# Decoder layer on one core: a shared key spread, gate logits in the output product, batches of four, experts woven from step 39

**Trace summary.** How to read it: one execution, slowest core, us unless ns; L and a number is a source line. 1 busy time by engine, 2 the same in 40 slices (tenths; PEclk the granted TensorE clock), 3 DMA queues, 4 the chain that set the end, 5 groups by cost and what they waited for, 6 DMA issues and landing times.

```text
span 591.1 us, 17434 instructions
## 1 busy us (share of the span) xinstructions
PE 496.9 (84%) x5258; PEld 389.3 (66%) x5258; DVE 481.1 (81%) x1710; ACT 433.7 (73%) x1290; POOL 437.8 (74%) x446
## 2 busy tenths in 40 slices
PE   5679888888888886999999999853888979999861
PEld 3456666666666673777776777653778879988720
DVE  3779999999999768688899889975798768999612
ACT  3899999999999764888988777622666646668704
POOL 6688898989889575166667788888777776788722
PEclk9889999999999888999999999975999999999987
DMA  2256666574562221111111111113233232723152
GB/s 76 97 193 229 229 234 234 204 202 121 150 195 54 62 56 54 42 43 42 42 43 32 51 36 42 48 51 94 71 79 88 72 88 67 223 72 95 50 178 71
DMA packets 71503, 60.69 MB, mean 103 GB/s; under 512 B 21592, under 2 KB 64758, under 8 KB 69110
## 3 DMA queue, kind: packets, MB, share of 16 engines
q1 hardware_dynamic: 66230, 50.03, 28.0%
q0 software_dynamic: 4608, 8.50, 4.3%
q10 hardware_dynamic: 576, 1.05, 0.6%
HBM read 28.50 MB, written 32.08 MB: 102 GB/s over the span
## 4 chain that ended last, share of the span: by engine, by line
POOL 22%; issue 22%; PE 21%; DVE 16%; ACT 12%; DMA 4%; SPq 1%; DVEq 0%; POOLq 0%; ACTq 0%
POOL l_keys L1066 8%; ACT l_weights L394 8%; POOL disp_dram L817 6%; POOL l_rs L1061 4%; PE ps L1473 3%; PE ps L348 3%; PE ps L1493 3%; PE ps L325 2%; PE ps L337 2%; POOL y_dram L1627 2%; POOL l_W1l L1074 2%; DVE a_ms L527 2%; DMA l_blk<-disp_dram 1%; DVE ps L509 1%; PE ps L320 1%
## 5 line engine op out<-in xcount | busy, mean ns | idle before, releaser
L1627 POOL DMA_INDIRECT y_dram<-l_keys,l_blk x80 | 83.6, 1045 | 26.6 <-issue 21.9
L394 ACT ACTIVATE l_weights<-ps,a_nb,a_rinv 128x64 f32<-128x64 f32 x256 | 99.7, 412 | 3.6 <-DVE a_nb L517 2.0
L817 POOL DMA_INDIRECT disp_dram<-l_R,x_pos x64 | 64.3, 1005 | 17.6 <-issue 17.0
L1066 POOL TENSOR_TENSOR l_keys<-x_kT,l_table 128x1024 f32<-128x1024 f32 x32 | 61.3, 1919 | 8.1 <-PE ps L882 8.1
L483 POOL TENSOR_TENSOR a_rinv<-a_ms,a_halfneg 128x10 f32<-128x10 f32 (+1 forms) x32 | 62.0, 1937 | 1.9 <-DVE a_ms L527 1.0
L394 ACT ACTIVATION_READ_ACCUMULATOR l_weights<-ps,a_nb,a_rinv 128x1 f32 x256 | 54.4, 212 | 0.0
L1134 DVE TENSOR_REDUCE x_mx<-ps 128x16 f32<-128x1024 f32 x32 | 39.1, 1223 | 17.3 <-PE ps L882 17.1
L1493 PE MATMUL ps<-l_table,l_keys 128*128 x320 | 44.0, 280 | 7.4 <-ACT l_keys L1578 7.1
L355 PE MATMUL ps<-l_R,l_shifted 128*128 128x512 f32 x64 | 37.5, 670 | 15.0 <-DVE l_R L523 11.4
L449 POOL TENSOR_TENSOR l_R<-l_weights,a_pa 128x512 f32<-128x512 f32 x32 | 33.3, 1042 | 21.9 <-DVE a_pc L611 21.9
L1565 ACT ACTIVATE l_keys<-ps,l_blk 128x128 f32<-128x128 f32 x80 | 25.1, 364 | 32.7 <-PE ps L1493 32.2
(11 more groups left out here) (235 smaller groups left out, 1646.1 us busy)
## 6 DMA issues: line engine op xcount, KB each, us to landing
disp_dram<-l_R SPq DMA_DIRECT2D x16, 1048.0 KB, 4.3
l_blk<-disp_dram SPq DMA_DIRECT2D x80, 65.5 KB, 2.0
l_shifted<-in_xT SPq DMA_DIRECT2D x32, 64.0 KB, 2.0
l_R<-in_x SPq DMA_DIRECT2D x32, 64.0 KB, 1.9
l_W1h<-v_dram SPq DMA_DIRECT2D x64, 32.0 KB, 2.5
x_dram<-a_xo SPq DMA_DIRECT2D x32, 64.0 KB, 1.9
l_W1l<-in_w SPq DMA_DIRECT2D x4, 512.0 KB
x_xa<-x_dram SPq DMA_DIRECT2D x32, 64.0 KB, 1.8
```

Source lines behind the costliest of these rows:

```text
L394: last = nc.scalar.activation(E[:, e.u4, g, :], ps_Sh[:, g % 2, g // 2, 0:D], ACT.Exp, bias=nb[:, e.u2, g:g + 1], scale=rinv[:, e.u4, g:g ...
L817: nc.gpsimd.indirect_dma_start(out=disp[:, :], out_offset=bass.IndirectOffsetOnAxis(ap=pos[:, B, k_, j:j + 1], axis=0), in_=R[:, t, k_, :] ...
L1066: G.tensor_tensor(KB[:, c.t % 3, :, :, :], kT[:, c.u4, :].rearrange("p (b k) -> p b k", b=2).unsqueeze(2).to_broadcast([P, 2, 8, T]), hm[: ...
L1627: G_.indirect_dma_start(out=Y[:, :], out_offset=bass.IndirectOffsetOnAxis(ap=blk[:, (2 * q + j) % NB, PLACE:PLACE + 1].bitcast(I32), axis= ...
```

**Starting point.**

- median of three runs: 596.45 us
- the profiled execution, its own time / span: 592.95 / 591.1 us
- TensorE matmul busy: 496.9 us (84%)
- VectorE busy: 481.1 us (81%)
- GpSimd busy: 437.8 us (74%)
- ScalarE busy: 433.7 us (73%)
- key spread L1066 on GpSimd: 32 of 1,919 ns
- row sends L817 on GpSimd: 64 of 1,005 ns
- pair stores L1627 on GpSimd: 80 of 1,045 ns

**Task.**

```
x = layernorm(x + own_attention(x))                   # 8 heads of 64, compressed, selected and windowed keys
x = layernorm(x + cross_attention(x, ctx))            # 16 heads of 8, 64 keys a sequence
  # q, k, v = split_heads(x@Wq+bq), split_heads(ctx@Wk+bk), split_heads(ctx@Wv+bv)
  # x + (softmax(q k^T / sqrt(8)) v) @ Wo + bo
t = rmsnorm(x) * norm_scale
logits = t @ gate_w + gate_b                          # 8 experts
top_v, top_i = top_k(logits, 2);  probs = softmax(top_v)
y = sum over the two chosen experts of probs * (swiglu(t @ w1 + b1) @ w2 + b2)
x = layernorm(x + (x + y))
```

**Change tried.** GpSimd spreads only heads' columns 0 to 3 of each group; columns 4 to 7 are copied by eight small transfers a tile on SyncE's queue, into tiles whose other places VectorE has set to zero. The gate's logits come out of the output product as eight more columns, so the turn of the normalised row, its copy and the gate's product go away; a product of the input row with the gate weights is added. Ranking goes in eight batches of four, two steps sooner. Pairs start at step 39; from there the turned sums and the output product lie in another bank. The bias's split into bfloat16 parts goes from VectorE to ScalarE, and some gate constants are made in the first nine steps.

```diff
-WEAVE = 44
+WEAVE = 39
+GATED = P + 8
-    BATCHES = ((0, 8), (8, 8), (16, 4), (20, 4), (24, 4), (28, 4))
+    BATCHES = tuple((t, 4) for t in range(0, tiles, 4))
     for step in range(tiles + LAG):
-        placed_rows = 2 * sum(n for t, n in BATCHES if step >= t + n + 18)
-        some = min(placed_rows - sent, 2 if step < tiles + 3 else 3) if step < tiles + 10 else 0
+        placed_rows = 2 * sum(n for t, n in BATCHES if step >= t + n + 16)
+        some = min(placed_rows - sent, 2 if step < tiles + 4 else 1) if step < tiles + 10 else 0
...
+    ps_oT_late, ps_y_late = ps[:, 7, 0:P], ps[:, 7, 512 - GATED:512]
...
# SyncE
+            if v.live:
+                if v.t == 0:
+                    sp.wait_ge(later.cleared, 10)
+                v.wait(sp, k_ready)
+                v.free(sp, scored, 3)
+                for g in range(2):
+                    for c in range(HALF, 8):
+                        s = slice(T * g + D * c, T * g + D * c + D)
+                        sp.dma_start(KB[s, v.t % 3, :, c, :], kT[s, v.u4, :].rearrange("p (b k) -> p b k", b=2)
+                                     ).then_inc(keys_in[v.t % 3], 16)
...
# TensorE
-                nc.tensor.matmul(ps_y, later.onesb[0:72, :], bo[:, :], start=True, stop=False, skip_group_check=True)
+                nc.tensor.matmul(ps_y[:, 0:P], later.onesb[0:72, :], bo[:, :], start=True, stop=False,
+                                 skip_group_check=True)
+                nc.tensor.matmul(ps_y[:, P:GATED], x1T[:, k.t % 12, :], gw[:, :], start=False, stop=False,
+                                 skip_group_check=True)
                 nc.tensor.matmul(ps_y, oT[:, k.u2, :], wo[:, :], start=False, stop=True,
...
+                pe.wait_ge(*keys_landed(d.t))
...
-                nc.tensor.transpose(ps_oT, o_[:, h.u2, :], idf[:, :]).then_inc(o_turned, 1)
+                nc.tensor.transpose(turned_place(at), o_[:, h.u2, :], idf[:, :]).then_inc(o_turned, 1)
...
-            if m.live:
-                m.wait(pe, row_ready)
-                m.free(pe, tT_ready, 1)
-                nc.tensor.transpose(ps_t, R[:, m.t, 0, 0:P], idf[:, :]).then_inc(t_turned, 1)
...
-                nc.tensor.matmul(ps_lg, tT[:, o.u2, :], gw[:, :], start=True, stop=True).then_inc(logits, 1)
...
# ScalarE
-            if m.live:
-                m.wait(act, t_turned)
-                m.free(act, logits, 2)
-                nc.scalar.activation(tT[:, m.u2, :], ps_t, ACT.Copy).then_inc(tT_ready, 1)
+            for i, source in enumerate((bo_raw[:, :], bo_rest[:, 0, :], bo_rest[:, 1, :])):
+                if w.t == 2 + 2 * i:
...
+                    nc.scalar.activation(bo[32 * i:32 * i + 1, :], source[32 * i:32 * i + 1, :],
+                                         ACT.Copy).then_inc(bo_made, 1)
...
# GpSimd
                 G.tensor_tensor(
-                    KB[:, c.t % 3, :, :, :],
-                    kT[:, c.u4, :].rearrange("p (b k) -> p b k", b=2).unsqueeze(2).to_broadcast([P, 2, 8, T]),
-                    hm[:, :].unsqueeze(1).unsqueeze(3).to_broadcast([P, 2, 8, T]),
+                    KB[:, c.t % 3, :, 0:HALF, :],
+                    kT[:, c.u4, :].rearrange("p (b k) -> p b k", b=2).unsqueeze(2).to_broadcast([P, 2, HALF, T]),
+                    hm[:, 0:HALF].unsqueeze(1).unsqueeze(3).to_broadcast([P, 2, HALF, T]),
...
# VectorE
-            d, g, k, l, o, w, v, z, y = (Tile(at, m) for m in (5, 8, 10, 11, 14, 1, 2, 14, 18))
+            d, g, k, l, w, v, z, y = (Tile(at, m) for m in (5, 8, 10, 11, 1, 2, 12, 16))
...
+                V.scalar_tensor_tensor(lg[:, lB % 2, l.t - BATCHES[lB][0], :], r[:, l.u2, P:GATED],
+                                       later.rs[:, l.t, 1:2], later.gb[:, :], ALU.mult, ALU.add).then_inc(lg_kept, 1)
...
# GpSimd in the expert stage: before which pair's stores a late row is sent
-            return 0 if row < 48 else 1 + (row - 48) // 2 if row < 56 else row - 50
+            return 0 if row < 44 else 1 + 2 * (row - 44) // 3
```

More of the change, by code:

```diff
@@ L625 @@
     CHUNK = P * FILL
-    WIDTH = 5 * P + 8 + 6 + 6 * 8 + NB + P + 4 + 8 * 2 * P
+    WIDTH = 5 * P + 8 + 8 + 1 + 6 + 6 * 8 + NB + P + 4 + 8 * 2 * P
     def __init__(self, nc, ctx, ap):
@@ L637, in __init__ @@
         self.table = sb("table", [P, self.WIDTH])
-        (self.idf, self.wq, self.wk, self.wv, self.wo, self.hm, self.bqc, self.bkc, self.bvc, self.ns, self.ns_next, self.first, self.gw, self.gb,
+        (self.idf, self.wq, self.wk, self.wv, self.wo, self.hm, self.bo_col, self.bqc, self.bkc, self.bvc, self.ns, self.ns_next, self.first, self.gw, self.gb,
          self.rt, eoff0, eoff1, self.pick, self.blocks, self.upper, self.vscale, self.voff, w2) = columns(
-             self.table[:, :], P, P, P, P, P, 8, 1, 1, 1, 1, 1, 1, E, E, E, E, E, E, self.NB, P, 2, 2, E * 2 * P)
+             self.table[:, :], P, P, P, P, GATED, 8, 1, 1, 1, 1, 1, 1, 1, E, E, E, E, E, E, self.NB, P, 2, 2, E * 2 * P)
         self.eoff = (eoff0, eoff1)
@@ L677, in __init__ @@
         self.B_made = sem("B_made")
-        self.y_ready, self.tT_ready = sem("y_ready"), sem("tT_ready")
+        self.y_ready = sem("y_ready")
         part = -(-self.WIDTH // 4)
@@ L693, in cross_attention @@
     H, D, T = 16, 8, 64
-    U, LAG = 4, CROSS_LAG
+    U, LAG, SPREAD = 4, CROSS_LAG, 5
+    TALLY = tiles - 1
     weights_at = {8 + 2 * e: e for e in range(8)}
-    BATCHES = ((0, 8), (8, 8), (16, 4), (20, 4), (24, 4), (28, 4))
+    BATCHES = tuple((t, 4) for t in range(0, tiles, 4))
     last_of = {t + n - 1: i for i, (t, n) in enumerate(BATCHES)}
@@ L720, in cross_attention @@
     Bpart = sb("Bpart", [72, 2, P], BF16)
-    gw = sb("gw", [P, 8])
+    gates, gw, ones, woT = sb("gates", [P, 8]), sb("gw", [P, 8]), sb("ones", [P, P]), sb("woT", [P, P])
     upper = sb("upper", [P, P], BF16)
     R = later.R
-    tT = sb("tT", [P, 2, P])
     lg = sb("lg", [P, 2, 8, 8])
@@ L729, in cross_attention @@
     m1, m2, r1, r2 = (sb(k, [P, 8]) for k in ("m1", "m2", "r1", "r2"))
-    df, e2, d1, p1, p2 = (sb(k, [P, 8]) for k in ("df", "e2", "d1", "p1", "p2"))
+    df, e2, d1 = (sb(k, [P, 8]) for k in ("df", "e2", "d1"))
     oh = sb("oh", [P, 2, 2, 8, 8])
     ohs = sb("ohs", [P, 2, 8, 8], BF16)
-    cum = sb("cum", [P, len(BATCHES) + 2, 8], BF16)
+    cum, ones32 = sb("cum", [P, len(BATCHES) + 2, 8]), sb("ones32", [P, P])
     cred = sb("cred", [P, 8])
@@ L749, in cross_attention @@
     ct = sb("ct", [P, 8, P])
-    x1T = sb("x1T", [P, 2, P])
+    x1T = sb("x1T", [P, 12, P])
     kT = sb("kT", [P, 4, P])
@@ L760, in cross_attention @@
     oT = sb("oT", [P, 2, P])
-    xb = sb("xb", [P, 4, P])
-    r = sb("r", [P, 2, P])
+    xb = sb("xb", [P, 8, GATED])
+    r = sb("r", [P, 2, GATED])
     st = sb("st", [P, 6])
@@ L779, in cross_attention @@
     xa_in, ct_in = ([sem(f"{k}{i}") for i in range(4)] for k in ("xa_in", "ct_in"))
[L780 to L783, removed]
+    xb_in, xb_base = [sem(f"xb_in{i}") for i in range(4)] + later.x_in, [0] * 4 + [16 * tiles // 4] * 4
+    k_spread, HALF = sem("k_spread"), 4
+    keys_in = later.xT_in[0:3]
+    row_ready, gate_sums, lg_kept = (sem(k) for k in ("row_ready", "gate_sums", "lg_kept"))
     gap, gap_exp, chosen, counted, ranked, rank_read, placed = (
@@ L803, in step_of, with turned_place, output_place @@
         return at[0] * U + at[1]
+    def turned_place(at):
+        return ps_oT if step_of(at) < WEAVE else ps_oT_late
+    def output_place(at):
+        return ps_y if step_of(at) < WEAVE else ps_y_late
     def fourth(sems, t):
@@ L819, in send_row, with keys_landed, bank_free @@
             in_=R[:, t, k_, :], in_offset=None).then_inc(scattered[part_of(B)], 16)
+    def keys_landed(t):
+        return keys_in[t % 3], 16 * tiles // 4 + 16 * 2 * (8 - HALF) * (t // 3 + 1)
+    def bank_free(pe):
+        pe.wait_ge(y_added, WEAVE - 10)
+        pe.wait_ge(oT_ready, WEAVE - 9)
     def bank_read(pe, n):
         if n == 2:
-            pe.wait_ge(lg_kept, tiles)
-            pe.wait_ge(rank_read, len(BATCHES) - 1)
+            pe.wait_ge(rank_read, sum(t + 15 < WEAVE + 2 for t in last_of))
+            pe.wait_ge(oT_ready, tiles)
+            pe.wait_ge(y_added, tiles - 1)
+        if n == 3:
+            pe.wait_ge(y_added, tiles)
+        if n > 2 and WEAVE + n - 16 in last_of:
+            pe.wait_ge(rank_read, last_of[WEAVE + n - 16] + 1)
         if n == tiles + 17 - WEAVE:
-            pe.wait_ge(rank_read, len(BATCHES))
-        if n == tiles + 19 - WEAVE:
             pe.wait_ge(tally_read, 2)
-    later.bank_read = bank_read
+    later.bank_read, later.bank_free = bank_read, bank_free
     def sync(sp):
         def slot(at):
-            a, h = (Tile(at, n) for n in (0, 9))
+            a, h, v = (Tile(at, n) for n in (0, 9, SPREAD))
             if a.live:
@@ L845, in slot @@
             if h.live:
-                h.free(sp, y_added, 4)
-                sp.dma_start(xb[:, h.u4, :], x1[h.t * P:h.t * P + P, :]).then_inc(h.ring(xb_in), 16)
+                h.free(sp, y_added, 8)
```

(154 more changed lines are left out.)

36 lines of the change are left out of this document (9 added, 27 removed).

**After the run.** Run time went up by 13.0%.

The changed kernel takes 672.96 us (median of 10 runs, 666.93 to 679.73), the one before 597.07 us in the same set: a ratio of 1.130 (95% interval 1.124 to 1.136), 13% slower. Ratios are of executions in the faster of two states alone, while medians take in every execution, so that the two can differ by some tenths of a per cent.

What follows compares the result with a forecast made beforehand. TensorE was taken to bound steady cross-attention steps, GpSimd their last steps and late rows and stores; gains of 2 + 2 + 6 to 8, about 11 us off 596.45, gave 585 us, 576 to 597 in 8 of 10 cases.

Steps and rivals of the forecast that it cites:

- The forecast's sum: Whole kernel: 2 + 2 + 6 to 8, about 11 us off 596.45, thus 585 us.
- the strongest rival: Cross-attention steps: SyncE's queue takes 5.6 us a step, 32 steps lose 19 us, 609 us; slower by over 2%: 0.08.
- TensorE is the limit of a steady step: Steady cross-attention steps: TensorE busy 50.00 of 50 us, GpSimd only 31.98.
- the halved spread buys nothing there: Steady cross-attention steps: GpSimd's halved key spread gains nothing; the logits' move gains a tenth of a microsecond or two a step.
- row sends join the spread: Near cross-attention's end: with two or three row sends a step, GpSimd sets the step; sends from step 20 relieve it.
- gain of 2 us: Cross-attention steps: 2 us together from the logits' move and from rows sent from step 20 on.
- The gain of 2 us at the start: First steps: bias split (1.79 + 1.83 us) goes to ScalarE, VectorE gets a clearing of key tiles; 2 us net.
- The earlier pairs: Pairs from step 39: first pair at about 390, not 411.27; most of these 21 us do not reach the end.
- The late rows: GpSimd after its steps: two late rows fewer at 1.27 us each save 2.5 us.
- the end of the kernel hangs on GpSimd there: Kernel's end: GpSimd's late rows and stores; pair 13's stores move by 6 us at least, TensorE tied to them.

**Why the prediction was wrong.**

The prediction was 585 us, 11 us faster; the kernel became 76 us slower.

- **The main cause is SyncE's issue rate in the cross-attention steps.** Eight issues take 5.82 us and the three larger transfers of a step bring it to 7.34 us, where a step had taken 5.14 us. With four transfers a tile in place of eight the kernel took 609.4 us in place of 673.0, so 63.5 of the 75.9 us hang on the second four; with none, 616.7 us; with the eight transfers put alone into the kernel before, 662.3 us in one run.
- **The step that failed is the price of an issue.** The forecast's sum has no term for SyncE's queue. The queue came as the strongest rival, with the eight transfers at 2.7 to 4 us a step and, if it took 5.6 us a step, 609 us. The lower bound was taken from three small loads that took 1.00 us together; the upper one, 0.5 us an issue, rests on no row that it names. The trace after the change shows 0.69 us an issue and 0.73 with the gap, so 5.8 in place of 4, and 7.3 us a step in place of 5.6: 2.2 us above the step before, on each of 32 tiles, some 69 us, where step 34 did begin 67.8 us later. The form of the rival was right and its size was not.
- **The trace before held a dearer issue.** 64 loads from memory on the same queue, in own attention, took 0.61 us each in the median (the row gives shortest, median and longest in ns). At that price eight are 4.9 us, and with 1.5 us for the three larger ones the queue is above the step's 5 us:

```profile
L280 SPq DMA_DIRECT2D l_W1h<-v_dram x64: 585/607/1667, 23.8 to 207.3; - x64
```

- **A saving off the path was bought on a queue that became the path.** The prediction held that TensorE is the limit of a steady step and that the halved spread buys nothing there; GpSimd had 31.98 busy us of 50 before. The change took 0.8 us a step (1,919 to 1,124 ns) from an engine with room and put 5.8 on the queue. Later, where row sends join the spread, its size does count, as predicted: the 24 steps took 126.5 us with four transfers a tile and 131.6 us without transfers, with GpSimd's full spread.
- **The lower clock follows, it does not lead.** From 250 to 300 us the granted clock is 0.78 in the mean, where it was 1.00, and TensorE has gaps; with four transfers a tile it is 1.00 again in that window. This makes a product slower (770 ns for a score product, 629 before) but not the step, which the queue sets.
- **Where the rest lies.** The profiled execution with four transfers a tile is 16.5 us longer than the one before. Own attention, which the change leaves as it is, has 2.5 of them, already in its first tiles; the first cross-attention steps, up to step 10's key spread, are 0.9 shorter, the 24 steps that follow 3.1 longer, and the stretch from step 34's spread to the end 11.8 longer. With eight transfers the same four stretches are 4.4, 11.4, 52.1 and 9.5 us longer.
- **The steps had no gain of 2 us even without the full queue.** With four transfers a tile 24 steps took 5.27 us each by GpSimd's spreads (253.72 to 380.19 us), 0.13 more than before. The windows from 280 to 375 us, first before, then with four transfers a tile, show VectorE (third figure after the length) with more work, 86.77 and 89.95 of 95 us, and TensorE (first) with less:

```profile
280.00:375.00 95.00, 92.25 (x1254) 68.04 (x1250) 86.77 (x257) 75.12 (x176) 72.75 (x59) 1.00 0.14 41
```

```profile
280.00:375.00 95.00, 89.71 (x1221) 66.16 (x1224) 89.95 (x288) 72.16 (x160) 73.43 (x68) 1.00 0.21 55
```

  VectorE has more small instructions (288 for 257), among them the ranking in eight batches in place of six, and it, not TensorE, comes nearer to being full. That this is the cause was not tried by itself.
- **The gain of 2 us at the start showed by 0.9 at most.** The bias split does take 0.31 us on ScalarE in place of 1.8 on VectorE. With four transfers step 10's spread begins at 253.72, before at 252.12, but own attention had also ended 2.5 us later. Without transfers the first steps were 4.0 us longer than before; why was not isolated.
- **The earlier pairs gave nothing.** The prediction let the first pair come 21 us earlier and step 41 follow 14 to 15 us behind it. After the change the first pair comes 23.3 us behind step 34's spread in place of 35.8, so 12.5 us were gained. But step 41, woven with pairs, follows 20.3 us behind the first pair (466.57 to 486.83), and so 43.5 us behind step 34's spread in place of 31.9: its output product comes late, and the addition behind it waits 5.02 us. GpSimd's late rows and stores wait for step 41, so with four transfers a tile pair 13's stores came 15 us later than before (494.7 for 479.6; 4.7 us of it were there at step 34's spread), not 6 earlier. Without transfers, pairs from 39 and from 44 took 616.7 and 612.7 us, with intervals that overlap: no difference is shown.
- **The late rows were miscounted.** By the rules of the two kernels 39 rows are sent within the steps before, not 36, and 25 are late, against 38 and 26 after. From the send at 408.31 us on, where the prediction starts its count, 28 sends were left before and 27 after: one fewer and 1.3 us, not two and 2.5. That the end of the kernel hangs on GpSimd there, as predicted, is borne out: three sends a step in place of one, so that eight rows fewer are late, brought 609.4 to 604.1 us.

Of the 12 us that stay with four transfers a tile, then, some 5 are GpSimd's late rows. The trace puts nearly all of the 12 behind step 34, where step 41 is late; that the woven pairs cause it is read from the trace and not shown by a run, and the other 7 us stay open between them and VectorE's longer ranking.

**What to carry to other kernels.**

Before work is moved to a queue of transfers, count its issues in a step, and take the price of one from the transfers in the trace that are most like it (ends, partitions, runs), reckoning with the dearest on that queue and more (here 0.61 us before, 0.69 after). A sum of issues near the step's length means that the queue is the next limit; the bytes hardly mattered here, as half of them took 0.06 us off an issue of 0.69. Halving the number of transfers was the quick test: it tells a full queue from a slow landing. And before a stage is woven earlier, ask what its work does to the last steps of the stage before: here the engine that must finish those steps in program order, GpSimd, came to its late rows later, and the earlier start showed no gain.

**What the runs showed of the hardware.**

- An issue of a transfer from SBUF to SBUF (8 partitions, two runs of 64 numbers each, 4 KB) kept SyncE's queue for 0.69 us, with half the data 0.62 us. Loads of 4 KB on 8 partitions from memory took 0.28 to 0.34 us, loads of 64 KB on 128 partitions mostly 0.32 to 0.43 us, and loads of 32 KB on 64 partitions, two runs of 64 numbers on each, 0.61 us in the median. So the price goes hardly with the bytes, and 0.6 us and more is not a matter of transfers within SBUF alone.
- The Trainium skill, "DMA: Bandwidth & Descriptors", section "Issuing engines are not separate DMA queues", says that the time a sequencer takes to start a transfer "is usually small relative to the DMA itself". For one transfer here it was 0.69 of the 1.79 us from the start of its issue to its landing in the chain of the kernel after, so not small. For eight in a row it was 5.82 us of issue a step, and the issue, not the landing, set the pace.
- VectorE's cast of 1x128 numbers to bfloat16 took 1.79 us before the change while GpSimd ran three key spreads in a row; the same cast two steps later took 0.22 us. A product of 128x8 with a scalar shows the same: 1.85 us under GpSimd's spreads in the kernel without transfers and with pairs from step 44, 0.22 us with four transfers a tile, where GpSimd was idle at that time.
